# Rounding of the turned queries and keys on another engine, with new stage orders

**Profile.** How to read it: one execution, slowest core, us unless ns; L and a number is a source line. 1 busy time by engine, 2 the same in 40 slices (tenths; PEclk the granted TensorE clock), 3 DMA queues, 4 the chain that set the end, 5 groups by cost and what they waited for, 6 DMA issues and landing times.

```text
span 112.0 us, 2072 instructions
## 1 busy us (share of the span) xinstructions
PE 105.6 (94%) x644; PEld 85.4 (76%) x644; DVE 94.4 (84%) x307; ACT 65.1 (58%) x145; POOL 16.0 (14%) x27
## 2 busy tenths in 40 slices
PE   4999999889999999999989999999999999999990
PEld 4989889547678797768978766678888888888860
DVE  5788899779977689988596989999999799899951
ACT  4689999998989733294613502636263373644410
POOL 6000016004004666000400800000000000000000
PEclk9999999999999999999999999999999999999998
DMA  3789700000000000000003986466009985763002
GB/s 86 209 232 423 336 6 6 6 0 0 0 0 6 0 0 0 3 0 6 12 12 126 287 283 222 173 235 177 16 18 258 287 296 210 235 180 125 0 0 94
DMA packets 7111, 12.78 MB, mean 114 GB/s; under 512 B 893, under 2 KB 2557, under 8 KB 6846
## 3 DMA queue, kind: packets, MB, share of 16 engines
q1 hardware_dynamic: 7102, 12.67, 34.6%
HBM read 12.00 MB, written 0.66 MB: 113 GB/s over the span
## 4 chain that ended last, share of the span: by engine, by line
PE 79%; DVE 8%; ACT 7%; issue 3%; POOL 0%; DVEq 0%; POOLq 0%
PE bank L729 13%; PE bank L731 13%; PE bank L730 13%; PE bank L867 12%; PE bank L738 6%; PE bank L854 5%; PE bank L921 3%; PE bank L825 2%; DVE junk L453 2%; PE bank L852 2%; PE bank L788 2%; PE bank L813 1%; ACT cx L600 1%; PE bank L807 1%; PE bank L892 1%
## 5 line engine op out<-in xcount | busy, mean ns | idle before, releaser
L706 ACT ACTIVATE hid_hi<-keys 128x512 fp32r<-128x512 f32 x28 | 17.5, 630 | 18.5 <-DVE keys L543 15.3
L543 DVE SCALAR_TENSOR_TENSOR keys<-bank,inT 128x512 f32<-128x512 f32 x32 | 21.1, 685 | 1.3 <-issue 0.6
L560 DVE TENSOR_TENSOR hid_lo<-keys,hid_hi 128x512 fp32r<-128x512 f32 x28 | 18.7, 685 | 0.9 <-ACT hid_hi L706 0.6
L867 PE MATMUL bank<-vw,prob 128*128 128x129 f32 x128 | 15.8, 278 | 0.0
L867 PEld LDWEIGHTS bank<-vw,prob 128*128 128x128 f32 x128 | 14.8, 192 | 0.7 <-issue 0.7
L729 PE MATMUL bank<-xm_hi,k_lo 128*128 128x512 f32 x32 | 14.5, 454 | 0.0
L453 DVE CUSTOM_DVE_ANT_0 junk<-bank,mask_b 128x512 bf16<-128x512 f32 x16 | 10.4, 688 | 3.0 <-PE bank L825 3.0
L731 PE MATMUL bank<-xm_hi,k_hi 128*128 128x512 f32 x32 | 12.5, 391 | 0.0
L730 PE MATMUL bank<-xm_lo,k_hi 128*128 128x512 f32 x32 | 12.5, 390 | 0.0
L729 PE MATMUL bank<-hid_hi,v_lo 128*128 128x512 f32 x28 | 11.2, 399 | 0.0
L731 PE MATMUL bank<-hid_hi,v_hi 128*128 128x512 f32 x28 | 10.9, 391 | 0.0
(11 more groups left out here) (131 smaller groups left out, 197.9 us busy)
## 6 DMA issues: line engine op xcount, KB each, us to landing
inT<-gate_rows SPq DMA_DIRECT2D x32, 256.0 KB, 4.3
keys<-keys_in SPq DMA_DIRECT2D x1, 1024.0 KB, 7.1
values<-values_in SPq DMA_DIRECT2D x1, 1024.0 KB, 9.2
out<-x_mid SPq DMA_DIRECT2D x4, 128.0 KB, 2.3
vecs_x<-x_in SPq DMA_DIRECT2D x1, 256.0 KB, 4.4
wa<-wa_in SPq DMA_DIRECT2D x1, 208.0 KB, 2.8
cx<-ctx_in SPq DMA_DIRECT2D x2, 96.0 KB, 2.7
cx<-ctx_in SPq DMA_DIRECT2D x1, 192.0 KB, 5.0
```

The source lines that it names most:

```text
L543: dve.scalar_tensor_tensor(hid[:, n % 3, :], bank[H_BANK[n % len(H_BANK)]][:, :], 0.0, gated[:, n % SLOTS, :], ALU.max, ALU.mult).then_inc ...
L560: dve.tensor_tensor(hid_lo[:, m % RING, :], hid[:, n % 3, :], hid_hi[:, m % RING, :].bitcast(F32), ALU.subtract).then_inc(hid_lo_ready, 1)
L706: act.activation(hid_hi[:, m % RING, :], hid[:, n % 3, :], ACT.Copy).then_inc(hid_hi_ready, 1)
L867: last = pe.matmul(bank_of(b, OUT + t)[:, WOA * a:WOA * a + WOA], prob[:, b % 2, a, j, P * t:P * t + P], vw[:, b, j, a, :], start=(j == 0) ...
```

**Timings so far.**

- time, median of 3 runs: 114.44 us (114.16 to 114.53)
- profiled execution: time, span: 113.83 us, 112.0 us
- PE busy: 105.6 us (94%)
- DVE busy: 94.4 us (84%)
- ACT busy: 65.1 us (58%)
- POOL busy: 16.0 us (14%)
- chain that ended last: PE 79%, DVE 8%, ACT 7%, issue 3%
- PE busy from 60 to 80 us: 19.98 of 20 us
- PE busy from 80 to 100 us: 20.00 of 20 us

**Computes.**

```python
# attention: x = ctx_768 (b, 256, 96), latents = layernorm(x) (b, 256, 128)
xn = layernorm(x, ln_x_g, ln_x_b); ln = layernorm(latents, ln_l_g, ln_l_b)
q = ln @ Wq.T
kv = jnp.concatenate([xn @ Wkv.T, ln @ Wlkv.T], axis=1)
qn = rmsnorm(q, qn_g) * SCALE
kn = rmsnorm(k, kn_g)
attn = jnp.einsum('bhid,bhjd->bhij', qn, kn)
attn = jnp.where(full_mask[:, None, None, :], attn, -jnp.finfo(attn.dtype).max)
attn = jax.nn.softmax(attn, axis=-1)
out = jnp.einsum('bhij,bhjd->bhid', attn, v) ... @ Wo.T + bo
# experts
gates = jax.nn.sigmoid(xt @ expert_sel.T); gate_full keeps the 4 largest of 32
scores = jax.nn.relu(jnp.einsum('nd,edf->nef', xt, keys)) * gate_full[:, :, None]
out = jnp.einsum('nef,efv->nv', scores, values)
```

**Patch.** The stage round_qk, two casts for each batch, moves from ACT to POOL, where it is a tensor_copy, and the order lists of all four engines are written anew. The casts of the expert keys (split_keys) stay on ACT and stand later in its order.

```diff
 POOL_ORDER = """
-    low_keys 0, mask 0, low_keys 1, low_keys 2, scale_bo 0, add_bias 0, low_keys 3, add_bias 1, low_values 0,
-    low_values 1, low_values 2, low_values 3
+    round_qk 0, mask 0, round_qk 1, low_values 0, scale_bo 0, low_keys 0, round_qk 2, low_keys 1, round_qk 3,
+    add_bias 0, low_keys 2, low_values 1, add_bias 1, low_keys 3, low_values 2, low_values 3
 """
...
 PE_ORDER = """
...
-    vlat 0, vctx 0, warm 20, project 1, turn_in 2, vctx 1, warm 21, vlat 1, warm 22, turn_qk 0, warm 23, vctx 2,
-    vlat 2, turn_in 3, row_max 0.0, turn_qk 1, vlat 3, row_max 0.1, row_max 1.0, project 2, turn_max 0, vctx 3,
...
+    warm 20, vlat 0, warm 21, project 1, vctx 0, turn_in 2, warm 22, warm 23, vlat 1, vctx 1, turn_qk 0, vlat 2,
+    vctx 2, row_max 0.0, turn_qk 1, turn_in 3, row_max 0.1, row_max 1.0, project 2, turn_max 0, vlat 3, vctx 3,
...
 ACT_ORDER = """
...
-    turn_in 1, sum_qk 0, vctx 0, vlat 0, norm_in 2, project 1, split_keys 0, turn_in 2, stats_in 3, vlat 1,
-    turn_qk 0, sum_qk 1, round_qk 0, norm_in 3, vctx 1, turn_in 3, turn_qk 1, round_qk 1, vlat 2, vctx 2,
...
+    turn_in 1, sum_qk 0, vlat 0, project 1, norm_in 2, vctx 0, stats_in 3, turn_in 2, vlat 1, sum_qk 1, vctx 1,
+    turn_qk 0, norm_in 3, split_values 0, turn_qk 1, vlat 2, split_keys 0, vctx 2, turn_in 3, project 2,
...
@@ gpsimd
+            def round_qk(b):
+                pool.wait_ge(qkT_ready, 2 * b + 1)
+                pool.tensor_copy(qT_hi[:, b, :], qT[:, b, :]).then_inc(qk_hi_ready, 1)
+                pool.wait_ge(qkT_ready, 2 * b + 2)
+                pool.tensor_copy(kT_hi[:, b, :], kT[:, b, :]).then_inc(qk_hi_ready, 1)
@@ scalar
-            def round_qk(b):
-                act.wait_ge(qkT_ready, 2 * b + 1)
-                act.activation(qT_hi[:, b, :], qT[:, b, :], ACT.Copy).then_inc(qk_hi_ready, 1)
-                act.wait_ge(qkT_ready, 2 * b + 2)
-                act.activation(kT_hi[:, b, :], kT[:, b, :], ACT.Copy).then_inc(qk_hi_ready, 1)
```

More of the change, by code:

```diff
@@ L57 @@
     warm 0, warm 1, warm 2, warm 3, warm 4, warm 5, warm 6, warm 7, warm 8, warm 9, warm 10, warm 11, warm 12,
-    turn_in 0, warm 13, warm 14, warm 15, warm 16, warm 17, warm 18, fold 0, project 0, turn_in 1, warm 19,
-    vlat 0, vctx 0, warm 20, project 1, turn_in 2, vctx 1, warm 21, vlat 1, warm 22, turn_qk 0, warm 23, vctx 2,
-    vlat 2, turn_in 3, row_max 0.0, turn_qk 1, vlat 3, row_max 0.1, row_max 1.0, project 2, turn_max 0, vctx 3,
-    row_max 1.1, weights 0.0, project 3, turn_max 1, turn_qk 2, weights 0.1, weights 1.0, row_max 2.0, turn_qk 3,
@@ L62 @@
[L62 to L71, removed]
+    turn_in 0, warm 13, warm 14, warm 15, warm 16, fold 0, project 0, warm 17, warm 18, turn_in 1, warm 19,
@@ new lines @@
+    warm 20, vlat 0, warm 21, project 1, vctx 0, turn_in 2, warm 22, warm 23, vlat 1, vctx 1, turn_qk 0, vlat 2,
+    vctx 2, row_max 0.0, turn_qk 1, turn_in 3, row_max 0.1, row_max 1.0, project 2, turn_max 0, vlat 3, vctx 3,
+    row_max 1.1, weights 0.0, project 3, weights 0.1, turn_max 1, turn_qk 2, attend 0.0, row_max 2.0, turn_qk 3,
+    weights 1.0, row_max 2.1, row_max 3.0, attend 0.1, turn_max 2, weights 1.1, row_max 3.1, weights 2.0,
+    attend 1.0, attend 1.1, turn_mid 0, turn_max 3, weights 2.1, weights 3.0, select 0, attend 2.0, turn_mid 1,
@@ new lines @@
+    weights 3.1, turn_gates 0, select 1, attend 2.1, turn_gates 1, attend 3.0, attend 3.1, turn_res 0,
+    turn_mid 2, up 0.0, up 0.1, select 2, up 0.2, turn_res 1, up 0.3, up 0.4, down 0.0, down 0.1, down 0.2,
+    up 0.5, down 0.3, up 0.6, up 0.7, turn_mid 3, down 0.4, up 0.8, down 0.5, up 0.9, select 3, down 0.6,
+    turn_gates 2, up 0.10, up 0.11, down 0.7, turn_gates 3, up 0.12, up 0.13, down 0.8, down 0.9, up 0.14,
+    down 0.10, up 0.15, up 1.0, down 0.11, down 0.12, turn_res 2, up 1.1, down 0.13, down 0.14, up 1.2, up 1.3,
@@ L72 @@
+    turn_res 3, up 1.4, down 0.15, up 1.5, down 1.0, up 1.6, down 1.1, up 1.7, down 1.2, up 1.8, down 1.3,
+    down 1.4, up 1.9, down 1.5, up 1.10, down 1.6, up 1.11, up 1.12, down 1.7, down 1.8, up 1.13, down 1.9,
+    up 1.14, up 1.15, down 1.10, down 1.11, down 1.12, down 1.13, down 1.14, down 1.15
 """
 POOL_ORDER = """
-    low_keys 0, mask 0, low_keys 1, low_keys 2, scale_bo 0, add_bias 0, low_keys 3, add_bias 1, low_values 0,
-    low_values 1, low_values 2, low_values 3
+    round_qk 0, mask 0, round_qk 1, low_values 0, scale_bo 0, low_keys 0, round_qk 2, low_keys 1, round_qk 3,
@@ L76 @@
+    add_bias 0, low_keys 2, low_values 1, add_bias 1, low_keys 3, low_values 2, low_values 3
 """
 DVE_ORDER = """
-    stats_in 0, norm_in 0, stats_in 1, scale_wo 0, norm_in 1, stats_in 2, sum_qk 0, norm_in 2, stats_in 3,
+    stats_in 0, norm_in 0, stats_in 1, scale_wo 0, norm_in 1, stats_in 2, sum_qk 0, stats_in 3, norm_in 2,
     norm_qk 0, sum_qk 1, norm_in 3, norm_qk 1, row_max 0.0, row_max 0.1, row_max 1.0, turn_max 0, sum_qk 2,
-    row_max 1.1, norm_qk 2, sum_qk 3, turn_max 1, norm_qk 3, row_max 2.0, row_max 2.1, row_max 3.0, out_proj 0,
@@ L81 @@
-    turn_max 2, stats_mid 0, row_max 3.1, norm_mid 0, out_proj 1, turn_max 3, stats_mid 1, turn_mid 0,
+    row_max 1.1, norm_qk 2, sum_qk 3, turn_max 1, norm_qk 3, row_max 2.0, row_max 2.1, row_max 3.0, turn_max 2,
+    out_proj 0, stats_mid 0, row_max 3.1, norm_mid 0, out_proj 1, turn_max 3, stats_mid 1, turn_mid 0,
     norm_mid 1, select 0, turn_mid 1, select 1, out_proj 2, stats_mid 2, norm_mid 2, out_proj 3, turn_mid 2,
-    stats_mid 3, up 0.0, up 0.1, up 0.2, select 2, up 0.3, up 0.4, norm_mid 3, split 0.4, up 0.5, up 0.6, up 0.7,
@@ L84 @@
[L84 to L88, removed]
+    stats_mid 3, up 0.0, up 0.1, up 0.2, select 2, up 0.3, up 0.4, norm_mid 3, up 0.5, split 0.4, up 0.6,
@@ new lines @@
+    split 0.5, up 0.7, up 0.8, turn_mid 3, split 0.6, split 0.7, select 3, up 0.9, up 0.10, split 0.8, split 0.9,
+    up 0.11, split 0.10, up 0.12, up 0.13, split 0.11, split 0.12, up 0.14, up 0.15, split 0.13, split 0.14,
+    split 0.15, up 1.0, up 1.1, up 1.2, split 1.0, split 1.1, up 1.3, up 1.4, split 1.2, split 1.3, up 1.5,
+    up 1.6, split 1.4, split 1.5, split 1.6, up 1.7, up 1.8, up 1.9, split 1.7, split 1.8, split 1.9, up 1.10,
+    up 1.11, up 1.12, split 1.10, split 1.11, up 1.13, split 1.12, up 1.14, split 1.13, up 1.15, split 1.14,
@@ L91 @@
 ACT_ORDER = """
-    stats_in 0, norm_in 0, constants 0, stats_in 1, turn_in 0, norm_in 1, fold 0, project 0, stats_in 2,
-    turn_in 1, sum_qk 0, vctx 0, vlat 0, norm_in 2, project 1, split_keys 0, turn_in 2, stats_in 3, vlat 1,
-    turn_qk 0, sum_qk 1, round_qk 0, norm_in 3, vctx 1, turn_in 3, turn_qk 1, round_qk 1, vlat 2, vctx 2,
[L95 to L103, removed]
+    stats_in 0, constants 0, norm_in 0, stats_in 1, turn_in 0, norm_in 1, project 0, fold 0, stats_in 2,
+    turn_in 1, sum_qk 0, vlat 0, project 1, norm_in 2, vctx 0, stats_in 3, turn_in 2, vlat 1, sum_qk 1, vctx 1,
+    turn_qk 0, norm_in 3, split_values 0, turn_qk 1, vlat 2, split_keys 0, vctx 2, turn_in 3, project 2,
+    split_keys 1, vctx 3, vlat 3, sum_qk 2, weights 0.0, project 3, weights 0.1, sum_qk 3, turn_qk 2, turn_qk 3,
+    weights 1.0, split_values 1, split_keys 2, weights 1.1, stats_mid 0, weights 2.0, turn_mid 0, split_keys 3,
+    weights 2.1, stats_mid 1, weights 3.0, select 0, turn_mid 1, select 1, turn_gates 0, weights 3.1,
+    turn_gates 1, split_values 2, stats_mid 2, turn_mid 2, stats_mid 3, select 2, split 0.4, split 0.5,
+    turn_mid 3, split_values 3, split 0.6, split 0.7, split 0.8, select 3, split 0.9, split 0.10, turn_gates 2,
+    turn_gates 3, split 0.11, split 0.12, split 0.13, split 0.14, split 0.15, split 1.0, split 1.1, split 1.2,
+    split 1.3, split 1.4, split 1.5, split 1.6, split 1.7, split 1.8, split 1.9, split 1.10, split 1.11,
+    finish 0, split 1.12, split 1.13, split 1.14, split 1.15
 """
@@ L364, in add_bias @@
                                    ALU.add).then_inc(bias_ready, 1)
-            run = {"mask": mask, "scale_bo": scale_bo, "add_bias": add_bias,
+            run = {"mask": mask, "round_qk": round_qk, "scale_bo": scale_bo, "add_bias": add_bias,
                    "low_keys": lambda q: low_part(q, keys, k_hi, k_lo, keys_hi_ready, keys_lo_ready),
@@ L711, in finish @@
                     act.activation(res[:, b, :], acc(b), ACT.Copy).then_inc(res_act_ready, 1)
-            run = {"constants": constants, "stats_in": stats_in, "norm_in": norm_in, "turn_in": turn_in, "project": project, "sum_qk": sum_qk, "turn_qk": turn_qk, "round_qk": round_qk,
+            run = {"constants": constants, "stats_in": stats_in, "norm_in": norm_in, "turn_in": turn_in, "project": project, "sum_qk": sum_qk, "turn_qk": turn_qk,
                    "split_keys": split_keys, "split_values": split_values, "split": lambda at: split(*at),
```

**Predicted.** ACT was taken as fullest engine from 16 to 28 us, with DVE nearly full, and PE as setting the pace after about 31 us; -1.1 + 0.5 gave about -0.6 us, so 113.8 us, range 112.6 to 115.1 us.

**Outcome.** Change in run time: -0.49%.

| | before | after |
|---|---|---|
| median, 22 runs each | 114.31 us | 113.62 us |
| fastest and slowest run | 113.81, 115.40 us | 113.52, 114.39 us |
| ratio to before, 95% interval | | 0.9951 (0.9932 to 0.9969) |
| profiled execution: time, span | 113.83, 112.0 us | 113.53, 111.7 us |

The kernel is faster by 0.49%, about 0.56 us. The two profiled executions are near the fastest of their kernels and lie 0.3 us apart; the medians lie 0.69 us apart. The traces alone therefore cannot explain the whole difference: part of it is in how much the runs of one kernel differ from each other. Of the changed kernel 16 of 22 runs lie between 113.52 and 113.74 us; of the kernel before only 5 of 22 lie within 0.2 us of its fastest.

The account below looks back on a forecast made before the run.

Parts of the forecast that it names:

- Relief of ACT: Batches 0 and 1, ahead of 24 us: about 1.9 us of casts leave ACT; gain 0.7 to 1.5 us, 1.1 likely.
- batches 2 and 3 had been taken to give nothing: Later batches: moving their casts off ACT gains nothing, as they fall under a full PE.
- A pair of casts on POOL: Between key copy and row maxima: a pair takes 0.9 to 1.9 us, up to 1 us later than on ACT.
- POOL holding DVE up: Eight casts on POOL, some beside small DVE steps, may cost DVE 0.3 to 0.7 us.
- what can be won is won in the opening and then carried through unchanged: After about 31 us PE sets the pace with work the change does not lessen, so the opening's gain stays.
- The sum of -1.1 and +0.5: Whole kernel: ACT's relief of 1.1 us less added POOL costs of 0.5 us, about -0.6 us, giving 113.8 us.
- The strongest way to the other side: Opening: casts of 1.27 us each hold up DVE's small steps, row maxima 1 us later, 115.2 us; slower overall 0.24.

**Why the prediction was right in its total, and where it missed.**

The change moved two casts per batch from ACT to POOL and rewrote the orders of all engines. Forecast were 113.8 us and a gain of 0.6 us; measured were 113.62 us, ratio 0.9951. **The main cause is the new orders and not the relief of ACT by itself.** Between the two traces, each of a run near its kernel's lowest time, the change saves 0.3 us: 0.2 us in the expert stage, which the casts do not touch, and 0.1 us ahead of it. The rest of the 0.69 us between the medians is that the changed kernel's runs lie closer to its fastest. The casts' new place is needed only inside the new opening: with all the new orders and the casts left on ACT the kernel took 115.04 us, with the casts moved under the old orders 115.12 us, both slower than the 114.3 us of before.

- *Relief of ACT, taken as 1.1 us.* Given the new orders, putting the casts back on ACT cost 1.0 us (ratio 1.0039 against 0.9951), and the first expert product came 1.02 us later. The weight loads of the row-max matmuls waited four times, 2.0 us in total, for the cast of the keys, PE itself twice, 0.6 us. Of the 1.02 us, 0.78 us stood at the first exact score matmul already; the other 0.24 us came later, though batches 2 and 3 had been taken to give nothing. The size held, but it is measured against the new orders, and it is not a gain over the kernel before: the prediction treated it as one.
- *A pair of casts on POOL, taken as 0.9 to 1.9 us.* It took 0.40 + 0.61 us, the same as on ACT. The bound had been set from a two-input operation of 1.27 us; the low end of the range was the right one.
- *POOL holding DVE up, taken as 0.3 to 0.7 us.* The sign held, the size depends on the orders: 0.24 us of excess in the change, 1.3 us in one trace of the kernel with the old orders, where a step on four columns took 0.94 in place of 0.18 us beside a subtraction on POOL. The page "SBUF — State Buffer" of the Trainium skill, section "Who interferes with whom", says that of a VectorE and a GpSimd instruction that both need the ports they share, the first to issue keeps them for its whole length and the other blocks fully; the trace agrees, since the held step ended when POOL's instruction of 1.27 us did. Not foreseen was the cost of the mask behind the casts: the first row maximum waited 1.43 us for it. It stands against the 0.86 us (1.02 less 0.16) by which the mask had held DVE before.
- *The step that failed: "what can be won is won in the opening and then carried through unchanged."* The row maxima did come 0.87 us earlier, but the first exact score matmul only 0.09 us and the first expert product 0.09 us, since PE then was the chain from 23.0 us on, not from 31. PE full of products of batches 2 and 3 swallowed the rest. The other 0.2 us between the two traces arose in the expert stage: two matmuls that add the residual (turn_res 0) moved ahead of the first expert product, into a stretch in which PE had been held up by 0.2 us. With the new expert orders alone the ratio was 0.9972 (0.9947 to 0.9998), with the new opening alone 0.9975 (0.9949 to 1.0001). The sum of -1.1 and +0.5 us came out near the total by luck: its gain in the opening was not there, and gains that it did not have made up for it.
- *What was not considered: differences between runs.* The fastest runs of the two kernels are 0.29 us apart, the medians 0.69 us. Two sources are seen. One is the gates: the first hidden tiles wait for gate rows that are loaded only 4 to 6 us ahead, and in the traces of three kernels that mix old and new parts DVE waited 1.1 to 1.2 us for one. When the first six of these loads were made early (with other data) in both kernels, the medians were 113.96 and 113.59 us, 0.37 us apart, and the changed kernel's runs shrank to 113.55 to 113.69 us. So late gate loads account for nearly all of the changed kernel's spread, as far as 12 runs show. That the change also suffers less from them than the kernel before fits the numbers (0.03 against 0.24 us), but the 0.24 us rests on a ratio whose interval, 0.9951 to 1.0003, touches 1. The other is PE's start: the first 26 warm matmuls took 4.58 to 5.92 us in eight traces. Under the old opening a start of 5.39 us in place of 4.88 us made the first projection 0.20 us later and DVE's last copy 0.22 us later; under the new one, which has two warm stages less ahead of that projection, 5.63 in place of 4.97 us made it 0.02 us later. As an estimate from the 10.05 us at which the first projection came in the trace with 5.92 us, such a start costs the kernel before 0.86 us, which would take its 113.80 us with early loads to 114.66 us: the three slowest of those 12 runs took 114.47 to 114.74 us.
- *The strongest way to the other side: casts of 1.27 us on POOL that hold up DVE's small steps, so that the row maxima come 1 us later on balance.* It was priced at 115.2 us; 1 us on 114.44 us would be 115.4 us. With the casts moved under the old orders the kernel did lose, at 115.12 us, though a cast took 0.62 us at most.

Left open: why the loads land late in fewer runs of the changed kernel, why the warm matmuls take longer in some executions, whether they explain all of the longer times of the kernel before, and what the two moves named here (turn_res 0, and the two warm stages) bring when each is made alone.

**What to carry to other kernels.**

When work moves to another engine in a kernel whose stages stand in fixed orders, price the move and the new orders as one: the move under the old orders, and all the new orders without the move, made this kernel slower by 0.6 and 0.4%. Before crediting freed time to the end, look for the engine that takes over the chain, and from which moment: here 0.87 us ahead of TensorE became 0.09 us behind it. And where two profiles differ by less than the medians do, look for a transfer that races its consumer, and settle it by issuing that transfer early, with other data if need be; and compare the first microseconds of the traces, since a late start is carried to the end when nothing behind it has slack.

**What the runs showed of the hardware.**

- A cast from fp32 to fp32r took on GpSimd what it takes on ScalarE: 0.40 us for 128x256 and 0.61 us for 128x512, half of a subtraction of 128x512 (1.27 us).
- The same GpSimd instruction costs VectorE nothing or 0.8 us, by what it meets. Beside a small step with all operands in SBUF (shift_c) VectorE stood for it; beside the row maxima, which read one operand from PSUM, both ran at full speed (0.68 us each, at 24.45 to 25.7 us of the changed kernel, with POOL at work from 23.2 to 26.3 us).
- With six 256 KB broadcast loads issued from 30.4 us on and not from 59.0 us on, the 12 runs of a 113.6 us kernel agreed within 0.14 us, where its 22 runs with the loads in their first place differed by up to 0.87 us.
- The first 26 matmuls of an execution, the same in every kernel here, took 4.58 to 5.92 us in eight traces, with the clock column of the profile at 1.00 in each; later warm matmuls took 0.11 us each.
